# Routing of the experts moved into the loop of a long convolution, with unread matmuls in its serial rest

### What is the reference?

```python
# x: (8, 256, 512); ctx: the same shape; 8 heads, H = 32 kernels of 512 taps
def _L1_xattn_ref(v, k, bias, x1, x2, num_heads):
    vr, x1r, x2r = (a.reshape(B, H, num_heads, L) for a in (v, x1, x2))
    kv = vr[:, :, :, None, :] * x2r[:, :, None, :, :]
    y = causal_convolution(kv, k)          # by rfft and irfft, cut to L
    y = y + kv * skip                      # skip: bias by (H, head)
    return jnp.einsum('bhijl,bhil->bhjl', y, x1r).reshape(B, D, L)

def _L1_ffn_ref(x, gate_kernel, w0_kernel, w1_kernel, wo_kernel):
    gate_logits = jnp.einsum('bsd,de->bse', x, gate_kernel)
    top_k_weights, top_k_indices = jax.lax.top_k(gate_logits, 2)
    top_k_weights = jax.nn.softmax(top_k_weights)
    combine = jnp.einsum('bsk,bske->bse', top_k_weights, one_hot(top_k_indices))
    h0 = jnp.einsum('bsd,edm->bsem', x, w0_kernel)
    h1 = jnp.einsum('bsd,edm->bsem', x, w1_kernel)
    return jnp.einsum('bse,bsem,emd->bsd', combine, jax.nn.silu(h0) * h1, wo_kernel)

x = x + _L1_xattn_ref(_layernorm(x), L1_xattn_k, fside_S2_0, ctx, ctx, 8)
x = x + _L1_ffn_ref(_layernorm(x), gate, w0, w1, wo)
```

### What does the change do?

A row of the residual is kept in another order in the last two layers: tile n holds, of each batch, the 16 rows 16n to 16n+15, which are those that h = 2n and h = 2n+1 make. The residual is stored to DRAM (`mid`) at the end of the gated MLP and read back in this order within the loop. The sums over heads of two values of h are then added to the tile straight from PSUM, without the way over DRAM. Each tile but the last gets its layer norm, its turning and its logits within the loop, and three groups of four tiles their choice, places and part of the table. `route_last` does the last tile and the last group. There, and at the start of the experts, TensorE is given matmuls of the identity whose results nobody reads.

```diff
+def keep_busy(pe, bank, ident, times):
+    for _ in range(times):
+        pe.matmul(bank, ident[:, :], ident[:, :], start=True, stop=True)
+
+def mixed_rows(tensor, n):
+    return bass.AP(tensor.tensor, ROWS * n * T, [[C * T, B], [T, ROWS], [1, T]])
...
 # gated_mlp, sync engine: store to mid at its end
+                if mid is not None:
                     for t in range(NB):
                         sp.wait_ge(added, TB * (last + t + 1))
+                        sp.dma_start(mid...[:, t * TB:(t + 1) * TB, :], residual[:, t * TB:(t + 1) * TB, :]).then_inc(mid_stored, 16)
...
 # Router: the steps that loop and rest share
+    def turn(self, pe, bank, n):
+        pe.wait_ge(self.xn_done, n + 1)
+        for tc in range(TC):
+            mm = pe.transpose(bank[:, tc * P:(tc + 1) * P], self.xn[:, n % 2, tc * P:(tc + 1) * P], self.ident[:, :])
+        mm.then_inc(self.turned, 1)
+    def score(self, pe, bank, n):
+        pe.wait_ge(self.turn_taken, n + 1)
+        for dc in range(TC):
+            mm = pe.matmul(bank[:, 0:EXPERTS], self.xn_t[:, dc * P:(dc + 1) * P], self.gate[:, dc, :], start=(dc == 0), stop=(dc == TC - 1))
+        mm.then_inc(self.logits_full, 1)
+    def grow_table(self, pe, g, k):
+        pe.wait_ge(self.hot_done, 3 * (2 * g + k + 1))
+        for t in range(GROUP_TILES):
+            mm = pe.matmul(self.book[0:2 * SLOT_TILES, self.TABLE], self.holds[:, k, t, :, :]..., self.hot_low[:, k, t, :],
+                           start=(k == t == 0), stop=(k == 1 and t == GROUP_TILES - 1))
+        mm.then_inc(self.table_grown, 1)
...
 # long_convolution, sync engine
             def load_tile(n):
+                if n == 0:
+                    sp.wait_ge(mid_stored, 16 * NB)
+                    sp.wait_ge(ln.norm_done, TILES)
...
+                sp.dma_start(residual[:, n, :], mixed_rows(mid, n)).then_inc(tile_landed[n % 2], 16)
+                sp.dma_start(ctx_tile[:, n % 2, :], mixed_rows(ctx_in, n)).then_inc(tile_landed[n % 2], 16)
+            def store_tile(n):
+                sp.wait_ge(conv_added, n + 1)
+                sp.dma_start(mixed_rows(out, n), residual[:, n, :]).then_inc(router.out_stored, 16)
+                sp.wait_ge(router.xn_done, n + 1)
+                sp.dma_start(mixed_rows(xn_rows, n), router.xn[:, n % 2, :]).then_inc(router.xn_stored[n % 2], 16)
-            def store_rows(h): ...   # and load_back(n), take_sum(h), add_back(n)
...
 # long_convolution, scalar engine
             for h in range(H):
+                n = h // 2
+                if h % 2 == 0:
+                    normalize_again(n)
+                elif n:
+                    router.normalize(act, residual, n - 1)
                 if h + 1 < H:
                     high(h + 1, 0)
                     high(h + 1, 1)
-                if h:
-                    take_sum(h - 1)
-                if h + 1 < TILES:
-                    normalize_again(h + 1)
                     high(h + 1, 2)
+                if h % 2 == 0 and n:
+                    router.deviation(act, n - 1)
+                if h % 2 == 1 and n:
+                    router.take_turn(act, side_ps[:, :], n - 1)
+                g = group_at(h, COUNT)
+                if g is not None:
+                    router.exponent(act, g)
...
 # long_convolution, vector engine: between weigh(h, 0) and weigh(h, 3)
+                if even: weigh_again(n)            # was: every h < 16
+                else: add_skip(n)
+                if even and n:
+                    add_conv(n - 1)                # adds sum_ps to the residual
+                    if n >= 2:
+                        router.take_logits(dve, side_ps, n - 2)
+                    router.spread_of(dve, residual, n - 1)
...              # aggregate, invert; choose, place, weigh, carry, combine, take_table, mark where group_at(h, ..) has a group
...
 # long_convolution, tensor engine
             for h in range(H):
                 convolve(h, 0)
+                if h == 0:
+                    move_scale_shift()             # 8 matmuls
                 convolve(h, 1)
                 if h:
                     sum_up(h - 1)
+                if even and n >= 2:
+                    router.score(pe, side_ps, n - 2)
+                g = group_at(h, COUNT)             # a group every 8 values of h, three in all
+                if g is not None:
+                    router.count_tokens(pe, g)     # 6 matmuls
+                g = group_at(h, GROW)
+                if g is not None:
+                    router.grow_table(pe, g, 0)
+                    router.grow_table(pe, g, 1)
                 convolve(h, 2)
-                if h < TILES:
-                    sum_eights(h)
+                if even:
+                    sum_eights(n)
+                elif n:
+                    pe.wait_ge(outer_done, n + 1)
+                    router.turn(pe, side_ps, n - 1)
                 convolve(h, 3)
...
+def route_last(nc, residual, router, routing, weights, xn_rows, out):
...
+        def _(dve):
+            router.spread_of(dve, residual, n); router.aggregate(dve, n); router.invert(dve, n)
+            router.take_logits(dve, logits_ps, n)
+            router.choose(dve, g, 0); router.choose(dve, g, 1)
+            router.weigh(dve, g); router.place(dve, g)
+            router.mark(dve, g, 0); router.mark(dve, g, 1)
+            router.take_table(dve, g); router.combine(dve, g)
...
+        def _(pe):
+            unread = unread_ps[:, 0:P]
+            keep_busy(pe, unread, router.ident, 16)
+            router.turn(pe, turn_ps, n)
+            router.score(pe, logits_ps, n)
+            keep_busy(pe, unread, router.ident, 14)
+            router.count_tokens(pe, g)
+            keep_busy(pe, unread, router.ident, 16)
+            router.grow_table(pe, g, 0)
+            router.grow_table(pe, g, 1)
+            pe.wait_ge(router.table_taken, ROUTE_GROUPS)
+            pe.transpose(table_ps[:, 0:2 * SLOT_TILES], router.table[:, :], ...).then_inc(table_turned, 1)
...
 # routed_experts, tensor engine; its own identity on GpSimd is gone
             with unless(pe, routing):
-                pe.wait_ge(ident_ready, 2)
+                first_full = pe.value_load(routing.last_tile[0:1, 0:1], min_val=0, max_val=1)
+                keep_busy(pe, out_ps[:, 0, 0:P], ident, 40)
```

More of the change, by code:

```diff
@@ L823, in _ @@
                     load(g)
-                if out is not None:
-                    last = (groups - 1) * NB
+                last = (groups - 1) * NB
+                if mid is not None:
                     for t in range(NB):
                         sp.wait_ge(added, TB * (last + t + 1))
-                        sp.dma_start(out.rearrange("b (cc p) t -> p (b cc) t", p=P)[:, t * TB:(t + 1) * TB, :],
-                                     residual[:, t * TB:(t + 1) * TB, :]).then_inc(stored, 16)
-                    sp.wait_ge(stored, 16 * NB)
+                        sp.dma_start(mid.rearrange("b (cc p) t -> p (b cc) t", p=P)[:, t * TB:(t + 1) * TB, :],
+                                     residual[:, t * TB:(t + 1) * TB, :]).then_inc(mid_stored, 16)
+                if out is not None:
+                    for t in range(TILES):
+                        sp.wait_ge(added, TB * last + t + 1)
+                        sp.dma_start(mixed_rows(out, t), residual[:, t, :]).then_inc(stored, 16)
+                    sp.wait_ge(stored, 16 * TILES)
         @block.gpsimd
@@ L1086, in long_convolution, with group_at @@
         HALF_TILES, HALF_H = TILES // 2, H // 2
-        BACK_AT = HALF_H + 3
+        CHOOSE, COUNT, PLACE, MARK, GROW = 11, 12, 13, 14, 15
+        def group_at(h, first):
+            g, rest = divmod(h - first, 2 * GROUP_TILES)
+            return g if rest == 0 and 0 <= g < ROUTE_GROUPS - 1 else None
         def cols_of(n):
@@ L1116, in load_tile @@
             def load_tile(n):
+                if n == 0:
+                    sp.wait_ge(mid_stored, 16 * NB)
+                    sp.wait_ge(ln.norm_done, TILES)
                 if n >= 2:
                     sp.wait_ge(outer_done, n - 1)
[L1119 to L1134, removed]
+                sp.dma_start(residual[:, n, :], mixed_rows(mid, n)).then_inc(tile_landed[n % 2], 16)
[5 more added lines that the diff above has]
+                sp.dma_start(mixed_rows(xn_rows, n), router.xn[:, n % 2, :]).then_inc(router.xn_stored[n % 2], 16)
             sp.dma_start(k_raw[:, :], k_padded).then_inc(k_in, 16)
-            sp.dma_start(skip[:, :], skip_cols).then_inc(skip_landed, 16)
             load_x(0)
+            sp.dma_start(skip[:, :], skip_mixed).then_inc(skip_landed, 16)
+            sp.dma_start(router.gate[:, :, :], gate.rearrange("(dc p) e -> p dc e", p=P)).then_inc(router.gate_landed, 16)
             for n, (part, done) in enumerate(((k_hi, k_hi_done), (k_lo, k_lo_done))):
@@ L1158, in _ @@
                     load_x(h + SLOTS)
-                if h:
[L1160 to L1167, removed]
+                if h % 2 == 1:
```

(154 more changed lines are left out.)

518 lines of the change are left out of this document (275 added, 243 removed).

### What did one profiled run look like?

One profiled execution on the slowest core, in us unless ns is written; L12 is line 12 of the kernel. 1 busy time (PEld: TensorE's weight loads), 2 busy tenths in 40 slices (PEclk: granted clock), 3 DMA queues, 4 the chain that ended last, 5 costly groups with the idle time before them and its releaser, 6 DMA issues. The chain is left out here.

```text
span 2174.5 us, 27886 instructions
## 1 busy us (share of the span) xinstructions
PE 1928.8 (89%) x10065; PEld 1429.9 (66%) x10066; DVE 1089.8 (50%) x1572; ACT 776.6 (36%) x1334; POOL 449.0 (21%) x379
## 2 busy tenths in 40 slices
PE   2889888888689999999988999954699999999996
PEld 1333333332368888888876778843589898889875
DVE  5777777786332323223336674546344444444442
ACT  2366666666521212112114332212333233333331
POOL 3121221100000000000006888830210202220211
PEclk7699999999889999999999999986799999999998
DMA  6233233320110100100007888954343424542431
GB/s 191 58 67 63 61 73 68 72 54 11 59 58 0 58 0 0 58 0 0 0 2 204 248 249 243 274 172 182 109 111 105 110 70 127 145 129 72 132 93 20
DMA packets 93292, 203.59 MB, mean 94 GB/s; under 512 B 17160, under 2 KB 27496, under 8 KB 93192
## 3 DMA queue, kind: packets, MB, share of 16 engines
q1 hardware_dynamic: 82648, 181.07, 29.2%
q0 software_dynamic: 8960, 18.89, 4.6%
q10 hardware_dynamic: 1584, 2.36, 0.5%
HBM read 151.13 MB, written 27.52 MB: 82 GB/s over the span
## 5 line engine op out<-in xcount | busy, mean ns | idle before, releaser
L360 ACT ACTIVATE a_weights<-a_score_ps 128x512 f32<-128x512 f32 x468 | 254.1, 595 | 164.3 <-PE a_score_ps L615 155.8
L445 DVE TENSOR_REDUCE a_maxima<-a_ring 128x2 f32<-128x1024 f32 x256 | 300.3, 1218 | 22.2 <-PE a_ring L587 22.1
L1352 PE MATMUL c_y<-c_toeplitz,c_kv_hi 128*128 128x512 f32 (+2 forms) x768 | 213.0, 358 | 2.4 <-ACT c_v_t L1177 1.3
L957 DVE TENSOR_TENSOR f_inter<-f_silu,f_gu_ps 128x512 f32<-128x512 f32 x64 | 44.0, 688 | 319.3 <-ACT f_silu L876 319.3
L1854 DVE TENSOR_TENSOR e_inter<-e_silu,e_unit 128x320 f32<-128x320 f32 (+1 forms) x88 | 50.8, 578 | 269.6 <-PE e_unit L1924 248.7
L876 ACT ACTIVATE f_silu<-f_gu_ps 128x512 f32<-128x512 f32 x64 | 38.3, 598 | 377.5 <-PE f_gu_ps L999 377.5
L1924 PE MATMUL e_unit<-e_x_hi,e_gu_hi 128*128 (+1 forms) x704 | 160.0, 350 | 13.0 <-issue 13.0
L1775 POOL DMA_INDIRECT out<-e_y,r_add_rows x40 | 64.7, 1618 | 509.3 <-DVE e_y L1871 500.5
L1352 PEld LDWEIGHTS c_y<-c_toeplitz,c_kv_hi 128*128 128x128 f32 x768 | 134.6, 189 | 48.1 <-issue 20.2
L1227 POOL TENSOR_TENSOR c_kv<-c_v_t,c_x_rows 128x512 f32<-128x512 f32 x128 | 148.1, 1168 | 54.5 <-PE c_y L1356 45.6
L1924 PE MATMUL e_unit<-e_x_hi,e_gu_lo 128*128 (+1 forms) x704 | 158.9, 348 | 0.0
(11 more groups left out here) (253 smaller groups left out, 3549.9 us busy)
## 6 DMA issues: line engine op xcount, KB each, us to landing
r_raw<-in_experts SPq DMA_DIRECT2D x64, 768.0 KB, 4.3
c_x_spread<-in_ctx_heads SPq DMA_DIRECT2D x128, 256.0 KB, 4.2
c_toeplitz<-k_split SPq DMA_DIRECT2D x32, 512.0 KB, 6.1
f_raw<-in_ffn SPq DMA_DIRECT2D x16, 768.0 KB, 6.7
conv_rows<-c_summed SPq DMA_DIRECT2D x32, 256.0 KB, 5.9
a_ctx_raw<-in_ctx SPq DMA_DIRECT2D x8, 512.0 KB, 3.5
a_stack0q<-a_qk_hi SPq DMA_DIRECT2D x64, 64.0 KB, 2.3
a_stack1k<-a_qk_hi SPq DMA_DIRECT2D x64, 64.0 KB, 2.3
```

What stands on the lines that cost most here:

```text
L360: act.activation(weights[:, step % 2, 2 * u + half, :], score_ps[:, (2 * pair + half) % BANKS, :], ACT.Exp, scale=SCALE).then_inc(exp_done, 1)
L445: dve.tensor_reduce(maxima[:, h // 8, :, h % 8 // 2, tc], unit_banks(("max", m, i)), AX.X, ALU.max).then_inc(taken, 1)
L957: dve.tensor_tensor(inter[:, par, :], silu[:, par, :], gu_ps[:, bank(g, t, m), 1, :], ALU.mult).then_inc(mult_done, 1)
L1352: pe.matmul(y[:, mc * P:T], products[:, h % 2, mc, cols], toeplitz[:, slot, part, 0:T - mc * P], start=(mc == k == 0), stop=False)
```

### How fast was the old version?

| what | value |
|---|---|
| median of three runs | 2170.13 us (2168.22 to 2175.26) |
| the profiled execution | 2176.28 us, span 2174.5 us |
| PE busy | 1928.8 us (89%) |
| DVE busy | 1089.8 us (50%) |
| ACT busy | 776.6 us (36%) |
| POOL busy | 449.0 us (21%) |

### Faster or slower?

The edit cost 2.1% of the run time.

The changed kernel takes 2217.78 us (median of four, 2210.87 to 2218.66) where the kernel before takes 2169.53 us: the ratio is 1.021, with a 95% interval of 1.018 to 1.024. It is 48 us slower. The profiled execution took 2217.61 us; its span is 2215.8 us, 41.3 us more than the span before.

The account below looks back on a forecast made before the run. The prediction took TensorE to limit the loop and a serial path to follow it. Its terms, -57 serial, +35 loop, +3 loop start, -3 unread matmuls, gave -22 us: 2148 us, range 2126 to 2172 us.

Parts of the forecast that it names:

- The serial part: From last head sum to first gather, 81.5 us before: some 24 us stay, about 57 us are saved.
- VectorE has room for its share: In the loop: VectorE, with 42 of 100 us to spare, can take the added steps on average.
- the term of 35 us for the loop: Loop growth from matmuls and table work added on TensorE, its limiting engine, of which little slack absorbs any.
- The matmuls added to the loop: TensorE's transposes and logits, 28 us for 15 tiles, and three groups of counting and table, about 12 us.
- The strongest way to slower: In the loop: ordered new steps free PSUM late, TensorE waits 1 us more per h, 2180 us; slower has chance 0.08.
- The unread matmuls: At the first experts: full clock gives back up to 7 us, part lost again; 3 us gained.
- The estimate of 9 us for that wait: Before the experts: some 9 us of waiting for the gather, against near 12.7 us of forty unread matmuls.
- 3 us were counted: Start of the loop: some 3 us later, because the first tile must be read back.

### Why was the prediction wrong?

The prediction was 2148 us, 22 us faster; the kernel became 48 us slower, 2217.8 us. The main cause: in the loop most of VectorE's small routing steps took 0.8 to 1.3 us instead of 0.19, because GpSimd's instructions beside them held them up. TensorE waited for VectorE and fell to a lower clock, and that is 55 of the 83 us by which the loop grew. Going through the terms of the prediction:

- **The serial part was right.** The prediction put 57 us saved between the last head sum and the first gather, and counted 24 us that stay, with some 60 short VectorE steps of 0.17 us. It measured 81.5 us before and 25.3 us after, with 52 VectorE steps below 0.3 us and 12 longer ones.
- **The first thing that failed is the sentence that VectorE has room for its share, and the term of 35 us for the loop that rests on it.** From first to last head sum the loop grew from 271.1 to 353.9 us, by 82.8 us. The prediction took VectorE's busy share as an average and gave the routing steps in the loop no time of their own; the 0.17 us that it had for such a step is that of the stretch behind the loop, where GpSimd is idle. In the loop, most steps on 32 values or fewer took 0.8 to 1.3 us if they read two SBUF operands.
- **This is the main cause, and it was shown from both sides.** With GpSimd's instructions cut to one column just while VectorE did the groups' steps, the loop took 299.1 us, 54.8 us less, and the steps took 0.19 us. With GpSimd cut for as many other values of h, 14 against 14, it took 355.2 us. With all work kept and three small buffers of the choice in PSUM, the kernel fell from 2217.8 to 2196.1 us, and the moved steps from about 1 us to 0.2 us. With the groups' steps moved behind the loop, the loop took 292.5 us, 61.4 us less. The smallest change, the three buffers, gave back 17.1 us of the loop; for the rest of the 55 us the evidence is the pair of kernels with GpSimd cut.
- **How the small steps become 55 us.** A group's choice is a chain on VectorE between two weighings. While it runs, the products wait, TensorE waits 2.95 to 4.6 us in front of head sums and 3.0 us in front of two groups' table matmuls, and the granted clock of the stretch falls from 1.00 to 0.83, a mix of 2.4 and 1.2 GHz; behind such a wait the same matmul lasts 0.63 us instead of 0.40. In the stretch of the first group TensorE was idle for 10.5 of 70 us. Its waits within the loop add up to 28.5 us (23.3 + 6.0, less the 0.8 us that the kernel before has too); that leaves, by an estimate, about 26 of the 55 us to the lower clock.
- **The matmuls added to the loop were priced somewhat too high.** The prediction had 28 us for the tiles and 12 us for the groups (28 instructions at its 0.16 us for three groups are 13 us), and 35 us after slack. With GpSimd light in the groups what is left of the growth is 28.0 us (299.1 - 271.1). With the groups' steps behind the loop it is 21.4 us (292.5 - 271.1), which is about what the steps of the tiles cost; the difference, 6.6 us, is about what the groups' matmuls cost.
- **The strongest way to slower was named in kind, but not in size or cause.** It said that the new steps, done in order between the weighings, make PSUM banks come free late, 1 us at each h and 2180 us in all, and gave slower a chance of 0.08. The loop was slow at five of eight values of h, where a group had its steps, and the reason was not the order of the steps but GpSimd's work beside them.
- **The unread matmuls gained nothing where a gain of 3 us was counted.** Without them the kernel took 2211.9 us against 2217.8, though the intervals overlap; by stretches they cost 8.1 us from the first gather on and gave back 0.9 us in the serial part. Sixteen in front of the last turning hold it up by 2.8 us (the input is ready at 1538.3, the turning starts at 1541.1), and the faster matmuls behind make up for it. Forty in front of the experts run for 11.0 us, while without them the turning starts 3.5 us after the gather is issued. The estimate of 9 us for that wait (the trace before has 7.9, from 1528.1 to 1536.0) was taken from a kernel in which it was the making of the identity that ended last, and that was gone.
- **The rest.** From the first gather to the end the changed kernel takes 9.8 us more. Of these, 3.7 us lie in front of the first expert's matmuls (23.3 against 19.6 us). Most of the other 6 us are four short waits of TensorE for VectorE at the borders of experts, 0.6 to 1.8 us, 5.1 us together; shortly before each, VectorE itself stood idle for 6.7 to 8.6 us, for which the profile shows no releaser. The kernel before has none of these waits, and their cause stays open. The loop began 4.8 us later where 3 us were counted; in the five other profiles of kernels with the same work in front of the loop it began between 1177.3 and 1186.6 us, against 1179.3 us here, so a term of this size can't be read from one profile.

Three facts of the profile before could have been read so. GpSimd was busy for 81.69 of 100 us in the loop. The step that adds to the residual from SBUF had a mean of 1140 ns there, while `c_outer_skip`, with the same shape but an operand in PSUM, had 677 ns. And the routing steps at 0.17 us stood in a stretch with GpSimd idle. The two rows, from the view by lines of the kernel before:

```profile
L1302 DVE TENSOR_TENSOR residual<-c_outer_skip,residual 128x512 f32<-128x512 f32 x16 | 18.2, 1140 | 0.0
L1297 DVE TENSOR_TENSOR c_outer_skip<-c_skip_ps,c_ctx_tile 128x512 f32<-128x512 f32 x16 | 10.8, 677 | 0.0
```

The Trainium skill says on its page SBUF — State Buffer, section Who interferes with whom, that "A DVE instruction with two SBUF inputs contends with a GpSimd instruction that reads SBUF", and that one with at most one SBUF input, outside the two-port modes, does not. The traces here agree for most of the small steps, 0.77 to 1.27 us against 0.16 to 0.20 us; some with two SBUF inputs took 0.19 or 0.21 us in the loop all the same. The same section says that `tensor_scalar` can take both ports too and that `tensor_reduce` never contends on this chip; here such `tensor_scalar` steps on eight values took 0.99 and 1.21 us in the loop and 0.17 us behind it, and the reductions 0.18 to 0.22 us anywhere.

### What carries over to other kernels?

Before small VectorE steps are moved under a loop, look at what GpSimd does there, and price each step that reads two SBUF operands, and `tensor_scalar` steps like those here, at about one GpSimd instruction, not at its time alone; by the steps measured here, an estimate, a chain of 20 is then 20 us, not 4. Keep one operand of such a chain in PSUM, or leave the chain where GpSimd is idle; spreading it over many iterations was not tried here. And filler matmuls have to end before the awaited input does, measured in the new kernel: once a matmul's input is there, each one still queued in front of it is lost time.

### What did the runs show that was not expected?

- A VectorE step on four values per partition took 1.27 us in the loop and 0.15 us behind it, a factor of eight, with no wait shown. The delay is inside the instruction's duration and looks like busy time. With the same steps and GpSimd light, VectorE was busy for 43.44 of 70 us in the stretch of the first group, and the loop got further in it; with GpSimd at work it showed 50.54.
- Which step pays depends on its neighbours. `r_rest`, which reads two SBUF operands, took 0.19 us in the changed kernel right behind a step that had just waited, and 1.32 us once the steps before it no longer did.
- With the unread matmuls the granted clock of the experts' first 32 us was 0.84 instead of 0.75, and the first matmul of an expert's weights still came 9.2 us later behind the gather: the level of the clock is not the aim, the time of the next needed result is.
